# Two edits to a two-layer transformer kernel: six-part weight subtractions on GpSimd, and later places for the turned maxima of layer 2

## What was changed

GpSimd's one subtraction of 128x1536 for each of the first three experts becomes six of 128x256, the semaphore following the last. In the list of layer 2, NT 2 and NT 3 of groups 1, 2 and 3 no longer stand right behind their N: NT 2 comes after two, NT 3 after four of the next group's events A. Group 3 has no next group, so its two are put behind empty places. Group 0 stays as it was.

```diff
         if k == of_head - 1 and hh % 2:
             order.append(("N", g, hh // 2))
-    return order + [("NT", g, 2), ("NT", g, 3)]
+        if hh == 0 and k in (1, 3) and g > 1:
+            order.append(("NT", g - 1, 2 + k // 3))
+    return order + [("NT", g, 2), ("NT", g, 3)] * (g == 0)
...
     maxima = [e for g in range(1, NG) for e in find_max(g)]
-    per_group, at = len(maxima) // (NG - 1), LEAD
+    maxima += [None] * 2 + [("NT", LASTG, 2), None, None, ("NT", LASTG, 3)]
+    per_group, at = NU + G4 + 2, LEAD
...
         for m in range(4):
-            to += found[cut[m]:cut[m + 1]] + main[m:m + 1]
+            to += [e for e in found[cut[m]:cut[m + 1]] if e] + main[m:m + 1]
...
                 elif kind == "WL" and n < WW:
                     pool.wait_ge(s["ehigh_done"], n + 1)
-                    G.tensor_tensor(ww[n % WW][:, 1, :, :], raw[n % 2], ww[n % WW][:, 0, :, :].bitcast(F32),
-                                    ALU.subtract).then_inc(s["elow_done"], 1)
+                    for k in range(KD):
+                        for o in range(0, 3 * FF, FF):
+                            high = ww[n % WW][:, 0, k, o:o + FF].bitcast(F32)
+                            last = G.tensor_tensor(ww[n % WW][:, 1, k, o:o + FF], raw[n % 2][:, k, o:o + FF], high, ALU.subtract)
+                    last.then_inc(s["elow_done"], 1)
```

## What the kernel has to compute

```python
# layer 0: attention over 16 heads of 16, beside it a tree of 255 sigmoid gates
xn = layernorm(x)
q, k, v = split(xn @ W_qkv + b_qkv)
attn = softmax(q @ k.T / 4) @ v @ W_out + b_out
gate = sigmoid((xn @ Wq.T) @ routers.T)
leaf_prob = product of gate or 1 - gate along each of 256 paths
x = x + attn + (leaf_prob @ leaf_values) @ Wout_w.T + Wout_b
# layer 1: causal attention over 16 heads of 16, beside it 2 shared and 8 routed experts
xn = layernorm(x)
K, Q, V = split(xn @ W_kqv + b_kqv)
attn = softmax(where(causal, Q @ K.T, -inf) / 4) @ V @ W_o + b_o
y = sum over experts of (silu(xn @ gate_w) * (xn @ up_w)) @ down_w * weight
x = x + attn + y
```

## The kernel as it stood

| what | value |
|---|---|
| time, median of 3 runs (lowest to highest) | 355.78 us (354.66 to 359.02) |
| the profiled execution's own time | 353.28 us |
| its span on the slowest core | 351.5 us (cores: 344.8 to 351.5) |
| TensorE matmul busy | 308.1 us, 88% |
| VectorE busy | 211.6 us, 60% |
| ScalarE busy | 164.8 us, 47% |
| GpSimd busy | 117.1 us, 33% |
| share of the chain of waits: TensorE, VectorE, ScalarE, DMA, issue | 74%, 10%, 6%, 4%, 4% |

### Its profile

The page is one execution under the profiler, slowest core; times in us unless marked ns, Lnnn a source line. Parts: engine busy times, 40 slices in busy tenths (PEclk is TensorE's granted clock), DMA queues, the critical chain, the costliest instruction groups (busy, mean ns, idle before and its releaser), DMA issues.

```text
span 351.5 us, 6739 instructions; the slowest of 8 cores (344.8 to 351.5 us)
## 1 busy us (share of the span) xinstructions
PE 308.1 (88%) x2532; PEld 231.8 (66%) x2532; DVE 211.6 (60%) x447; ACT 164.8 (47%) x316; POOL 117.1 (33%) x211
## 2 busy tenths in 40 slices
PE   1679989799968998998899999989789899898995
PEld 0659879789957976876688888656454344344454
DVE  2854673756866257325865985778747668577013
ACT  3324555448453216354344663323126566474871
POOL 5156530436737324443565624335320000000000
PEclk9989879688896569989999999999999989899999
DMA  7975659555566400433324359920019300000001
GB/s 177 307 178 108 140 107 196 112 99 99 110 158 144 90 2 3 92 105 112 100 73 120 115 182 180 281 73 0 0 21 189 83 0 4 0 2 0 2 2 60
DMA packets 58353, 33.61 MB, mean 96 GB/s; under 512 B 40149, under 2 KB 52058, under 8 KB 57938
## 3 DMA queue, kind: packets, MB, share of 16 engines
q1 hardware_dynamic: 55762, 29.22, 35.3%
q10 hardware_dynamic: 2496, 3.93, 4.3%
q0 software_dynamic: 64, 0.03, 0.1%
HBM read 25.06 MB, written 8.17 MB: 95 GB/s over the span
## 4 chain that ended last, share of the span: by engine, by line
PE 74%; DVE 10%; ACT 6%; DMA 4%; issue 4%; ACTq 1%; SPq 0%; DVEq 0%
PE PS L1115 39%; PE PS L1329 6%; PE PS L1287 5%; PE PS L1200 5%; PE PS L1311 4%; PE PS L1173 4%; DVE piece L713 2%; DVE nmp L886 2%; DMA piece<-in_w_qkv 2%; PE PS L1211 2%; DMA scr_c<-piece 2%; PE PS L1296 2%; PE PS L1119 1%; DVE piece L858 1%; ACT piece L1086 1%
## 5 line engine op out<-in xcount | busy, mean ns | idle before, releaser
L1115 PE MATMUL PS<-xb,piece 128*128 128x512 f32 (+1 forms) x336 | 83.3, 400 | 10.1 <-DVE piece L858 7.2
L1115 PEld LDWEIGHTS PS<-xb,piece 128*128 128x128 f32 x336 | 62.3, 218 | 23.2 <-issue 6.6
L886 DVE TENSOR_REDUCE nmp<-PS 128x1 f32<-128x512 f32 (+1 forms) x96 | 53.7, 596 | 30.2 <-PE PS L1290 28.1
L1086 ACT ACTIVATE piece<-PS 128x1024 f32<-128x1024 f32 (+3 forms) x64 | 42.8, 706 | 18.6 <-PE PS L1314 10.1
L1115 PE MATMUL PS<-piece,piece 128*128 128x512 f32 (+1 forms) x216 | 46.5, 359 | 0.0
L700 POOL TENSOR_TENSOR piece<-piece,piece 128x512 fp32r<-128x512 f32 x20 | 28.9, 1443 | 42.1 <-ACT piece L1052 42.1
L1115 PEld LDWEIGHTS PS<-piece,piece 128*128 128x128 f32 x216 | 35.3, 196 | 5.2 <-issue 0.3
L1287 PE MATMUL PS<-piece,piece 103*128 103x512 bf16 (+1 forms) x96 | 31.7, 360 | 0.0
L1311 PE MATMUL PS<-piece,piece 103*128 103x512 bf16 (+3 forms) x128 | 30.0, 308 | 1.7 <-ACT piece L1058 0.9
L713 DVE TENSOR_TENSOR piece<-piece,piece 128x128 fp32r<-128x128 f32 (+3 forms) x26 | 22.4, 886 | 14.0 <-ACT piece L1025 13.5
L696 POOL TENSOR_TENSOR piece<-piece,piece 128x512 f32<-128x512 f32 x16 | 21.2, 1328 | 26.1 <-DVE piece L861 26.1
(11 more groups left out here) (158 smaller groups left out, 514.3 us busy)
## 6 DMA issues: line engine op xcount, KB each, us to landing
piece<-in_w_gate SPq DMA_DIRECT2D x10, 256.0 KB, 3.4
piece<-in_w_up SPq DMA_DIRECT2D x10, 256.0 KB, 4.0
piece<-in_w_down SPq DMA_DIRECT2D x10, 256.0 KB, 4.1
scr_qk<-piece SPq DMA_DIRECT2D x8, 256.0 KB, 2.9
piece<-scr_v SPq DMA_DIRECT2D x8, 256.0 KB, 3.8
piece<-scr_cmb ACTq DMA_DIRECT2D x8, 256.0 KB, 3.4
piece<-scr_qk SPq DMA_DIRECT2D x28, 64.0 KB, 2.7
scr_c<-piece ACTq DMA_DIRECT2D x32, 48.0 KB
```

What stands on the lines that cost most here:

```text
L886: V.tensor_reduce(nmp[:, hh, i, part:part + 1], PS[:, BANK[event], 0:a_width(i, part)], AX.X, ALU.max).then_inc(s["a_maxed"], 1)
L1086: A.activation(PT[n % 2][:, 2 * p:2 * p + 2, 0:w], PS[:, 2 * p:2 * p + 2, 0:w], ACT.Exp, scale=SCALE).then_inc(s["p_ready"], 1)
L1115: last = M.matmul(to, left(a, k), right(z, k), start=start and n == 0, stop=stop and n + 1 == len(passes))
```

## Measured

Faster: a run takes 2.4% less time than it did.

The changed kernel took 345.66 us (median; 344.33 to 358.51) beside 354.35 us for the kernel before in the same measurement: a ratio of 0.9762, with an interval of 0.9728 to 0.9797. The ratio leaves out single executions in which the cores of a die ran some per cent longer at a lower clock, such as the 358.51 us of the changed kernel. The forecast was 348.3 us.

A forecast was written before the change was run, and what follows sets the result against it. TensorE, working through its list in order, was taken as bound by latency, waiting for VectorE, itself held by GpSimd in the first layer. 355.8 - 3 (first layer) - 4.5 (layer 2) = 348.3 us, range 343.5 to 352.5 us.

The forecast's parts named there:

- VectorE is held to the end of GpSimd's instruction: First layer: VectorE waits out GpSimd's 3.45 us subtractions; six parts leave about 0.8 us each, removing 4.2 us, 3 on the path.
- GpSimd's longer total is free: First layer: GpSimd grows by about 1 us for each expert, but its low parts are needed only much later.
- Of 5.1 us of waits in layer 2, 4.5 us reach the end: Layer 2: TensorE's three waits for split maxima, 5.1 us, mostly pass behind two blocks of the next group; 4.5 us gained.
- That neither VectorE nor ScalarE takes the gain back: Layer 2 stretch of 63.00 us: VectorE works 43.92 and ScalarE 38.05, so neither takes the gain back at once.
- The way to the other side: VectorE held for all six parts, turned maxima stalling on three shared banks: first layer loses 3 us, layer 2 gains nothing, 359 us.

## Afterwards

### Why the prediction was right, and where its make-up was not

The main cause: VectorE's small instructions no longer wait out whole weight subtractions of GpSimd, and TensorE no longer stands behind VectorE's split of the maxima at the ends of layer 2's groups. Each edit alone took about 1.4% off: with only the subtractions split the kernel took 350.07 us (ratio 0.9856, 0.9823 to 0.9889), with only the turned maxima moved 349.33 us (0.9865, 0.9822 to 0.9908), with both 345.66 us (0.9762, 0.9728 to 0.9797). By the mean of the cores' spans 3.8 us and 4.4 us make the 8.2 us of both. A part of each is TensorE's granted clock, which the prediction left out altogether. Its mean was 0.923 before, 0.931 with only the split, 0.926 with only the later maxima and 0.934 with both; (1 - clock) times the span gives 26.9, 23.9, 25.4 and 22.5 us of lost clock a core. One drop to 0.50 loses 1.7 us in this measure and cost 1.5 us of time in layer 2, so up to 2.7, 1.3 and 4 us of the three gains are the clock; that is an estimate, which takes every drop at the price that it had in layer 2. The forecast took 7.5 us off 355.8 us, for 348.3 us; its median of three runs of before lay 1.4 us above that of seven.

- **VectorE is held to the end of GpSimd's instruction: right, and the 3 us that it was to bring came to 3.8 us.** On all eight cores VectorE's scaling or a pair of low parts ran up to 3.3 us too long beside each 3.45 us subtraction; with six parts of 0.75 us it was at most 0.6 us. The prediction took 4.2 us of holding off and 3 us off the path. Measured are 4.9 us of holding (7.1 to 2.2 us a core) and 3.8 us off the mean span. The holding was a little under-sized, in the hold that stays (about 0.7 us for each subtraction, not 0.8) and in reading the holds from one core (6.6 us; the eight have 7.1 us). The traces show the gain at the second subtraction: that step of the first layer went from 14.5-15.1 us to 11.9-12.4 us, and TensorE's gap in it from 2.7 to 1.1 us. At the first subtraction the step didn't shrink. How the 3.8 us divide into shorter gaps and fewer drops of the clock, and whether the one brings the other in the first layer, stays open; that the forecast took no account of the clock and still came near is in part luck.
- **GpSimd's longer total is free: right.** The six parts cost 1.0 us more for each expert, and nothing waited for it.
- **Of 5.1 us of waits in layer 2, 4.5 us reach the end: the sum was near, the make-up wrong.** This is the step that failed. The waits still total 1.8 us (three of 0.46 to 0.91 us), so 3.3 us of waiting went, not 4.5 us: VectorE's chain of the last row maximum and five small instructions takes 1.7 us (322.38 to 324.11 us in the profile of before; the prediction spoke of 2.6 us or so of VectorE work, without a row for it) and only some of it is covered. What the waits were worth by themselves is 3.2 us: 83.9 us from the first addition of the experts' results to the end on cores where the clock never fell, against 80.7 us after; that is 1.25 us for each of two boundaries between groups and 0.7 us for the last. The other 1.9 us of the 85.8 us of before is the clock, which the prediction left out: behind a wait of 1.7 us it fell to 0.50 for some 3 us, at 1.5 us a drop, on every core of before at least once, and on three cores it fell again in the last 8.6 us. With the maxima moved no drop followed these waits; the one near the end stayed, on two of eight cores. That the two missed parts nearly made up for one another was luck.
- **That neither VectorE nor ScalarE takes the gain back: right.** With only one group's turned maxima moved, the period in which their wait falls went from 20.92 to 19.67 us and the next part kept its length.
- **The way to the other side** (held for all six parts alike, and stalls on the shared banks) didn't come: the longest hold was 0.6 us, and the periods shortened on all cores.

Can the clock's part be had without taking the wait away? Not in this way. With six throw-away matmuls put in front of each wait, the clock stayed at 1.00 through the waits, but on six of eight cores it fell in the last 8.6 us (0.79 there), where it did so on three of eight before. The time was that of before, ratio 1.0001 (0.9967 to 1.0034), and over ten executions the mean granted clock was 0.924, beside 0.923. Why the drop comes at the end more often then wasn't tried. What is firm is the 1.25 us a boundary; how many drops fall behind the waits was read from single executions, and it varies: with only the subtractions split, all three waits were there and still five of eight cores had no drop.

The Trainium skill, "TensorE: Matmul & The Clock Gate", section "HAM oscillation — how this bites in real kernels", tells of a kernel whose matmuls stop for a DMA wait of 3 to 5 us in each round and start again at half clock. The traces agree in kind, and with a shorter wait: 1.7 us of idleness, then 0.50. The same skill, "Perfetto Trace Analysis", section "Optimizing Scalar/DVE Operations", advises for ScalarE and VectorE to break instructions up where they cause bubbles on other engines though their own isn't saturated; here the same with GpSimd, at 33% busy, took 1.4% off.

### What to carry to other kernels

A duration far above the shortest of the same instruction is a wait in disguise: look for the GpSimd instruction that it ends with, and cut that one up, even if its total grows. Where an engine works through a fixed list, put a few independent pieces between a short chain on another engine and the instruction that needs it; count the chain's length to see how many. And price a wait of TensorE from periods with and without a drop of the granted clock, for here a drop of 1.5 us cost as much again as a wait of 1.25 us, and filling the wait with throw-away work didn't buy it back.

### What the runs showed of the hardware that was not expected

- A wait of 1.7 us was enough for the granted clock to go to 0.50 for three microseconds, but not always: the same wait on other cores of the same execution had no drop behind it (periods of 22.45 and 20.92 us).
- Drops avoided at one place needn't raise the clock of the whole: with the waits filled, none came behind them, but 30 matmuls at the end took 5.34 us on six of eight cores and 4.08 us on two, where before they took 5.33 us on three, and the mean granted clock stayed at 0.924 beside 0.923.
- Splitting GpSimd's subtractions alone raised TensorE's mean granted clock from 0.923 to 0.931, though it adds no matmul and takes none away.
- Beside a running subtraction of GpSimd, VectorE's low part with one operand in PSUM took its usual 0.42 us, while its neighbours with both operands in SBUF took 2.53 us instead of 0.48 us for the pair.
